# A graph attention layer on one core: where the transposes of the last stage stand among the projection matmuls

## The chip, the cores and the metric

The kernel runs on one core of one Trainium2 chip. The metric is the device time of one execution in microseconds. Engines are named as in the profile: PE is TensorE, PEld its weight loads, DVE is VectorE, ACT is ScalarE, POOL is GpSimd, SP is SyncE.

## The reference

A graph attention layer over 4096 nodes with 16 heads of 64 channels, followed by a residual and a layer norm. The adjacency matrix is sparse: about 8 neighbours per row.

```python
seq = (x @ W_seq).reshape(N, H, DH)                    # N=4096, H=16, DH=64
scores = leaky_relu(score1[:, :, None] + score2[:, None, :], 0.2)
attn = softmax(scores + (1 - adj) * -65500, axis=-1)
hidden = einsum('hij,jhd->ihd', attn, seq).reshape(N, 1024)
out = layernorm(x + elu(hidden @ W_out + b_out))
```

## The kernel before

The program has three parts. `project_search_sort` computes `seq`, finds each row's neighbours and sorts the rows by how many they have. `hard_rows` handles rows that fit nowhere. `gather_and_finish`, from 543 us of the span to its end, is the fused stage that the change touches; nothing before it changes.

`gather_and_finish` works on 32 tiles of 128 rows. Tile i has COUNT[i] neighbour slots, in the order in which tiles are handled: 4, 5 x3, 6 x4, 7 x4, 8 x5, 9 x4, 10 x3, 11 x3, 12, 13, 14, 18, 4; that is 271 slots in all. The document calls COUNT[i] K. The work of tile i is:

- POOL gathers one row of `seq` per partition for each slot into `near`, a ring of 19 slots (L1025). A gather waits until the slot that stood in its ring place 19 slots ago has been transposed: `slot_turned`. After the gathers of tile i POOL fetches the residual of tile i-1 (L1032), computes the inverse root of tile i-3 (L1038), which waits for DVE's variance of that tile (L1144), and stores tile i-5 (L1042).
- DVE computes the scores (L1084 to L1092), which need all gathers of the tile, ACT their exponent (L1255), DVE the weights (L1101 to L1105). Then DVE multiplies each slot by its weights (`weigh`, L1112) and counts up `weighted`.
- PE transposes each weighted slot in 8 pieces of 128x128 (`turn`, L1211), all slots of a tile adding up in the accumulator `accT`, of which there are two. The last piece of a slot counts up `slot_turned`.
- When the last slot of a tile is turned, ACT copies the accumulator to half precision (`high`, L1262), and DVE computes what that copy lost (`low`, L1119). In DVE's order `low(i-1)` stands between `weigh(i, 0)` and `weigh(i, 1)`; add_positive (L1126), add_negative (L1131) and norm (L1137 to L1144) of tile i-2 stand behind weigh 1, 2 and 3. The scores of tile i+1 stand ahead of the last weigh, its weights behind it.
- PE then projects the tile (`project`, L1233): 2 halves of 512 columns, each a bias matmul (L1227) and 24 matmuls of 128x512 in half precision. 16 of the 24 read `hT_hi`, so the first waits for `high`; the last 8 read `hT_lo` and wait for `low`. ACT reads each half out of PSUM (L1269, L1270).

The order on PE is written out by hand: while tile i is turned, tile i-1 is projected. After the 8 transposes of slot s comes the share of the 48 projection matmuls that belongs to that slot, 48/K of them. `project(i, first, last)` issues the matmuls with the numbers from first to last, and the bias matmul ahead of numbers 0 and 24.

Of the kernel before, what the change touches and what calls it, by code (L numbers as in the profile page):

```python
# [906 lines left out]
def gather_and_finish(nc, x, stage, w_hi, w_lo, b_out, seq_d, rec_d, out, identf, N, D, NT, KT, ROW):  # L907
# [7 lines left out]
    COUNT = [CAPS[T] for T in TILES]  # L915
# [4 lines left out]
    def ring(i, s):  # L920
        return (BASE[i] + s) % RING

    def use(i, s):
        return (BASE[i] + s) // RING
# [7 lines left out]
    with ExitStack() as ctx:  # L932
# [6 lines left out]
        def sem(name):  # L939
            return ctx.enter_context(nc.semaphore(name))  # L940
# [48 lines left out]
        slot_turned = sem("slot_turned")  # L989
# [12 lines left out]
        @block.sync  # L1002
        def _(sp):
            sp.dma_start(rec[:, :, :], rec_d.rearrange("(t p) r -> p t r", p=P)).then_inc(rec_in, 16)
            sp.dma_start(b_in[:, :], b_out.partition_broadcast(2)).then_inc(bias_in, 16)
# [60 lines left out]
        def _(dve):  # L1066
            steps = 0

            def offsets(i):
                T, par, K = TILES[i], i % 2, COUNT[i]  # L1070
                dve.tensor_tensor(offset[:, par, 0:K, :],
                                  masked[:, T, 0:K].rearrange("p (k o) -> p k o", o=1).broadcast_to([P, K, HEADS]),
                                  rec[:, T, R_S1:R_ALL].rearrange("p (o h) -> p o h", o=1).broadcast_to([P, K, HEADS]),
                                  ALU.add).then_inc(offset_ready, 1)

            def scores(i):
                nonlocal steps
                par, K = i % 2, COUNT[i]
                for s in range(K):
                    dve.wait_ge(near_in[ring(i, s)], 16 * (use(i, s) + 1))  # L1080
# [121 lines left out]

        @block.tensor
        def _(pe):
            def turn(i, s):
                par, n = i % 2, BASE[i] + s
                if s == 0 and i >= 2:
                    pe.wait_ge(hT_low, i - 1)
                pe.wait_ge(weighted, n + 1)
                for c in range(KT):  # L1210
                    mm = pe.matmul(accT[:, par, c, :], near[:, ring(i, s), c * P:(c + 1) * P], identf[:, :],  # L1211
                                   start=(s == 0 and c % 4 == 0), stop=(s == COUNT[i] - 1), is_transpose=True,
                                   skip_group_check=True)
                mm.then_inc(slot_turned, 1)

            def project(i, first, last):

                par = i % 2
                for m in range(first, last):
                    c, j = m // PER, m % PER  # L1220
                    if j == 0:
                        if m == 0:
                            pe.wait_ge(hT_high, i + 1)
                            pe.wait_ge(bias_made, 1)
                        if i >= 1:
                            pe.wait_ge(z_read, 2 * CH * (i - 1) + 2 * (c + 1))
                        pe.matmul(z_ps[:, c, :], lift[:, :], b_pair[:, c * 512:(c + 1) * 512], start=True, stop=False)  # L1227
                    if j == 2 * KT:
                        pe.wait_ge(hT_low, i + 1)
                    k = j // 2 if j < 2 * KT else j - 2 * KT  # L1230
                    part = w_lo if j < 2 * KT and j % 2 else w_hi
                    rows = hT_hi if j < 2 * KT else hT_lo
                    mm = pe.matmul(z_ps[:, c, :], rows[:, par, k, :], part[:, k, c * 512:(c + 1) * 512],  # L1233
                                   start=False, stop=(j == PER - 1))
                    if j == PER - 1:
                        mm.then_inc(z_done, 1)

            ALL = CH * PER
            for i in range(NT):
                K = COUNT[i]  # L1240
                for s in range(K):
                    turn(i, s)
                    if i >= 1:
                        project(i - 1, ALL * s // K, ALL * (s + 1) // K)
            project(NT - 1, 0, ALL)

        @block.scalar
# [80 lines left out]
```

## Time and profile before

| | us |
|---|---|
| median of 3 runs | 1232.8 (1230.38 to 1232.82) |
| profiled execution | 1235.18 |
| its span | 1233.1 |
| PE busy | 1061.9 (86%) |
| DVE busy | 917.3 (74%) |
| POOL busy | 842.4 (68%) |
| ACT busy | 377.9 (31%) |
| DMA engines, mean | 257 GB/s |

Spans and times of rows are those of the profiled execution, which took 1235.18 us with a span of 1233.1 us. The fused stage is all that runs after 543 us. Busy time of PE is a sum of modelled matmul durations that overlap, so the pace of PE is to be read from the distance between starts.

### The profile page before, as it was taken

The numbers are of one execution on the slowest core, as the hardware profiler recorded it, in microseconds if no ns is written. First come the engines' busy times: TensorE is split into PE (matmuls) and PEld (weight loads), VectorE is DVE, ScalarE is ACT, GpSimd is POOL, SyncE is SP. The second block draws the span as 40 slices with busy tenths as digits, with TensorE's granted clock in tenths as the row PEclk, the third lists the DMA queues.
The fourth block names the chain that finished last, engine by engine and source line by source line (L and its number), as shares of the span: only waits on it lengthen the run. The fifth ranks groups of instructions, "written<-read, shape, count | busy, mean of one in ns | idle before, by whom it ended". The sixth has DMA issues, their size and how long they took to land.

```text
span 1233.1 us, 17613 instructions
## 1 busy us (share of the span) xinstructions
PE 1061.9 (86%) x6888; PEld 708.7 (57%) x6888; DVE 917.3 (74%) x1387; ACT 377.9 (31%) x443; POOL 842.4 (68%) x474
## 2 busy tenths in 40 slices
PE   3999998999989418917999999999999999988692
PEld 1566665666656208915566666666666665655461
DVE  6977757777786059716889888988888889977762
ACT  4155645656641120034222222221212121111121
POOL 7939969999952700036578888888888888887501
PEclk9999998999999758968999999999999999999897
DMA  8458988999999583548577888888888889888501
GB/s 342 154 202 314 355 353 328 323 330 342 330 309 297 169 269 112 173 122 267 162 237 258 292 280 267 286 279 282 299 277 310 286 289 299 292 283 265 158 18 68
DMA packets 100899, 316.93 MB, mean 257 GB/s; under 512 B 11063, under 2 KB 44855, under 8 KB 96724
## 3 DMA queue, kind: packets, MB, share of 16 engines
q0 software_dynamic: 49376, 171.59, 42.3%
q1 hardware_dynamic: 41652, 110.45, 26.7%
q10 hardware_dynamic: 9792, 33.82, 7.1%
q8 instruction: 52, 0.85, 0.3%
q14 instruction: 27, 0.22, 0.1%
HBM read 271.52 MB, written 51.97 MB: 262 GB/s over the span
## 4 chain that ended last, share of the span: by engine, by line
PE 28%; DVE 14%; issue 7%; ACT 2%; DMA 2%; POOL 1%; DVEq 1%; SPq 0%; POOLq 0%
PE z_ps L1233 16%; PE accT L1211 12%; DVE near L1112 8%; DVE stage L1126 2%; DVE stage L1131 2%; DMA near<-seq_scratch,rec 2%; ACT hT_hi L1262 1%; PE z_ps L1227 1%; ACT near L1250 1%; DVEq L1138 1%; DVE stats L1137 1%; DMA b_two<-in_L_gnn_b_out_dram 1%; POOL near L1025 0%; POOL out_dram L1042 0%; DVE mv L1139 0%
## 5 line engine op out<-in xcount | busy, mean ns | idle before, releaser
L1025 POOL DMA_INDIRECT near<-seq_scratch,rec x271 | 378.3, 1396 | 104.3 <-issue 70.8
L1211 PE MATMUL accT<-identf,near 128*128 128x128 f32 x2168 | 287.0, 276 | 68.1 <-DVE near L1112 66.5
L1211 PEld LDWEIGHTS accT<-identf,near 128*128 128x128 f32 x2168 | 249.9, 142 | 139.3 <-DVE near L1112 100.0
L1112 DVE TENSOR_TENSOR near<-near,weight 128x1024 f32<-128x1024 f32 x271 | 322.7, 1218 | 1.1
L253 POOL TENSOR_TENSOR adj_in<-adj_in,number 128x4096 f32<-128x4096 f32 x32 | 283.2, 8894 | 31.4 <-DMA adj_in<-in_adj_dram 31.3
L529 PE MATMUL seq_ps<-w_hi,xT_hi 128*128 128x352 f16 (+1 forms) x736 | 230.3, 321 | 7.3 <-DVE w_lo L329 7.0
L529 PE MATMUL seq_ps<-w_lo,xT_hi 128*128 128x352 f16 (+1 forms) x736 | 230.1, 321 | 0.0
L1233 PE MATMUL z_ps<-w_out_hi,hT_hi 128*128 128x512 f16 x512 | 195.4, 382 | 0.0
L1233 PE MATMUL z_ps<-w_out_lo,hT_hi 128*128 128x512 f16 x512 | 194.7, 380 | 0.0
L356 DVE MAX8 cand<-adj_in 128x8 f32<-128x1024 f32 x128 | 147.3, 1213 | 19.6 <-POOL adj_in L253 19.1
L532 PE MATMUL seq_ps<-w_hi,xT_lo 128*128 128x352 f16 (+1 forms) x736 | 156.8, 320 | 0.0
L601 ACT ACTIVATE unused<-adj_in 128x4096 bf16<-128x4096 f32 x32 | 115.8, 3619 | 58.9 <-POOL adj_in L253 58.9
L1233 PE MATMUL z_ps<-w_out_hi,hT_lo 128*128 128x512 f16 x512 | 130.8, 380 | 0.0
L1269 ACT ACTIVATE stage<-z_ps 128x512 f32<-128x512 f32 x64 | 38.2, 597 | 289.5 <-PE z_ps L1233 289.2
L529 PEld LDWEIGHTS seq_ps<-w_hi,xT_hi 128*128 128x128 f16 x736 | 72.6, 99 | 50.7 <-DVE w_lo L329 8.5
L532 PEld LDWEIGHTS seq_ps<-w_hi,xT_lo 128*128 128x128 f16 x736 | 72.4, 98 | 43.0 <-issue 0.6
L529 PEld LDWEIGHTS seq_ps<-w_lo,xT_hi 128*128 128x128 f16 x736 | 72.5, 99 | 40.9 <-issue 0.3
L337 DVE TENSOR_TENSOR xT_lo<-xT_ps,xT_hi 128x1024 f16<-128x1024 f32 x32 | 39.2, 1224 | 69.0 <-ACT xT_hi L595 68.6
L1119 DVE SCALAR_TENSOR_TENSOR hT_lo<-accT,hT_hi 128x1024 f16<-128x1024 f32 x32 | 39.1, 1223 | 59.5 <-ACT hT_hi L1262 59.5
L1233 PEld LDWEIGHTS z_ps<-w_out_hi,hT_hi 128*128 128x128 f16 x512 | 50.1, 98 | 51.7 <-issue 15.5
L1038 POOL TENSOR_TENSOR rstd<-var,half 128x1 f32<-128x1 f32 x32 | 31.4, 982 | 68.6 <-DVE var L1144 68.2
L1233 PEld LDWEIGHTS z_ps<-w_out_hi,hT_lo 128*128 128x128 f16 x512 | 50.3, 98 | 43.8 <-issue 0.6
(185 smaller groups left out, 1097.1 us busy)
## 6 DMA issues: line engine op xcount, KB each, us to landing
adj_in<-in_adj_dram SPq DMA_DIRECT2D x32, 2048.0 KB, 10.3
seq_scratch<-blank SPq DMA_DIRECT2D x32, 520.0 KB
xin<-in_x_dram ACTq DMA_DIRECT2D x32, 512.0 KB, 10.0
values<-seq_scratch SPq DMA_DIRECT2D x4, 4096.0 KB, 15.0
seq_scratch<-seq ACTq DMA_DIRECT2D x28, 520.0 KB, 8.8
near<-seq_scratch,rec POOLq DMA_INDIRECT x271, 5.9
stage<-in_L_gnn_W_seq_dram SPq DMA_DIRECT2D x8, 512.0 KB, 10.7
stage<-in_L_gnn_W_out_dram SPq DMA_DIRECT2D x1, 4096.0 KB, 24.8
```

Source lines behind the costliest of these rows:

```text
L253: pool.tensor_tensor(adj_in[:, t % ADJS, :], adj_in[:, t % ADJS, :], number[:, :], ALU.mult).then_inc(is_numbered, 1)
L337: dve.tensor_tensor(xT_lo[:, buf, :, :].rearrange("p (b k) i -> p b k i", b=2), xT_ps[:, :, :, :], xT_hi[:, buf, :, :].rearrange("p (b k) ...
L356: mx = dve.max(cand[:, 0, 8 * q:8 * (q + 1)], adj_in[:, t % ADJS, q * QN:(q + 1) * QN])
L529: pe.matmul(seq_ps[:, par, c, 0:width], xT_hi[:, buf, k, :], part[:, k, c * width:(c + 1) * width], start=(k == 0 and part is w_hi), stop= ...
L532: mm = pe.matmul(seq_ps[:, par, c, 0:width], xT_lo[:, buf, k, :], w_hi[:, k, c * width:(c + 1) * width], start=False, stop=(k == KT - 1))
L601: act.activation(unused[:, :], adj_in[:, t % ADJS, :], ACT.Sign, accum_out=degree[:, t:t + 1]).then_inc(summed, 1)
L1025: pool.indirect_dma_start(near[:, ring(i, s), :], None, seq_d, bass.IndirectOffsetOnAxis(ap=rec[:, TILES[i], s:s + 1].bitcast(U32), axis=0 ...
L1112: dve.tensor_tensor(rows, rows, weight[:, i % 2, s, :].rearrange("p (h o) -> p h o", o=1).broadcast_to([P, HEADS, DH]), ALU.mult).then_inc ...
L1119: dve.scalar_tensor_tensor(hT_lo[:, par, :, :], accT[:, par, :, :], H_LIFT, hT_hi[:, par, :, :], ALU.mult, ALU.subtract).then_inc(hT_low, 1)
L1211: mm = pe.matmul(accT[:, par, c, :], near[:, ring(i, s), c * P:(c + 1) * P], identf[:, :], start=(s == 0 and c % 4 == 0), stop=(s == COUNT ...
L1233: mm = pe.matmul(z_ps[:, c, :], rows[:, par, k, :], part[:, k, c * 512:(c + 1) * 512], start=False, stop=(j == PER - 1))
L1269: act.activation(e[:, par, c * 512:(c + 1) * 512], z_ps[:, c, :], ACT.Exp, scale=Z_SCALE).then_inc(z_read, 1)
```

## The change

`turn` takes a function `between`, calls it after each of its 8 transposes, and hands it the number c of the piece. `slot_turned` is still counted up by the eighth piece. `between` issues the share of the projection that belongs to that piece: with steps = 8 K pieces in a tile, piece m gets the matmuls from 48 m // steps to 48 (m+1) // steps. Number and kind of all instructions and their waits stay the same; only the order on PE changes, within each slot.

```diff
-            def turn(i, s):
+            def turn(i, s, between):
 ...
-                mm.then_inc(slot_turned, 1)
+                    if c == KT - 1:
+                        mm.then_inc(slot_turned, 1)
+                    between(c)
 ...
             for i in range(NT):
-                K = COUNT[i]
-                for s in range(K):
-                    turn(i, s)
-                    if i >= 1:
-                        project(i - 1, ALL * s // K, ALL * (s + 1) // K)
+                steps = KT * COUNT[i]
+                for s in range(COUNT[i]):
+                    def between(c):
+                        m = KT * s + c
+                        if i >= 1:
+                            project(i - 1, ALL * m // steps, ALL * (m + 1) // steps)
+
+                    turn(i, s, between)
             project(NT - 1, 0, ALL)
```

## Rows read from the trace of the kernel before

**Rows 1.** Windows view: busy us per engine, TensorE clock, DMA share, GB/s.
```profile
600.00:700.00 100.00, 100.00 (x596) 61.74 (x595) 85.39 (x141) 27.73 (x44) 77.41 (x56) 1.00 0.78 250
850.00:900.00 50.00, 47.53 (x296) 30.05 (x294) 44.51 (x69) 10.37 (x16) 41.85 (x31) 1.00 0.88 298
1000.00:1050.00 50.00, 45.73 (x293) 30.38 (x293) 44.16 (x66) 9.34 (x14) 41.63 (x31) 1.00 0.89 295
```

**Rows 2.** Waits view, 557 to 1200 us: us in total, times, longest.
```profile
POOL near L1025 <- issue: 68.6, 224, 0.5
PE accT L1211 <- DVE near L1112: 66.5, 44, 28.2
DVE hT_lo L1119 <- ACT hT_hi L1262: 59.5, 29, 3.9
```

**Rows 3.** Timeline, one slot inside a tile of K=7: start us, duration us.
```profile
700.34 0.38 PE L1233 MATMUL z_ps<-w_out_lo,hT_hi 128*128 128x512 f16 x1
700.34 1.01 PEld L1211 LDWEIGHTS accT<-identf,near 128*128 128x128 f32 x8
700.56 1.04 PE L1211 MATMUL accT<-identf,near 128*128 128x128 f32 x8
...
701.32 0.10 PEld L1233 LDWEIGHTS z_ps<-w_out_hi,hT_hi 128*128 128x128 f16 x1
701.43 0.38 PE L1233 MATMUL z_ps<-w_out_hi,hT_hi 128*128 128x512 f16 x1
...
701.65 0.38 PE L1233 MATMUL z_ps<-w_out_lo,hT_hi 128*128 128x512 f16 x1
```

**Rows 4.** Timeline, from one tile of K=7 to the next.
```profile
712.90 1.04 PE L1211 MATMUL accT<-identf,near 128*128 128x128 f32 x8
...
713.78 1.67 PE L1233 MATMUL z_ps<-w_out_hi,hT_lo 128*128 128x512 f16 x7
713.98 1.02 ACT L1262 ACTIVATE hT_hi<-accT 128x1024 f16<-128x1024 f32 x1 [3.79 <-PE accT L1211]
715.03 1.22 DVE L1119 SCALAR_TENSOR_TENSOR hT_lo<-accT,hT_hi 128x1024 f16<-128x1024 f32 x1 [1.74 <-ACT hT_hi L1262]
...
715.29 1.04 PE L1211 MATMUL accT<-identf,near 128*128 128x128 f32 x8
...
716.26 0.39 PE L1227 MATMUL z_ps<-b_pair,lift 2*128 2x512 f16 x1
```

**Rows 5.** Timeline of PE, a tile of K=9: slots 1, 4 and 8.
```profile
888.12 1.09 PE L1211 MATMUL accT<-identf,near 128*128 128x128 f32 x8
...
895.59 1.09 PE L1211 MATMUL accT<-identf,near 128*128 128x128 f32 x8 [0.76 <-DVE near L1112]
...
904.09 1.04 PE L1211 MATMUL accT<-identf,near 128*128 128x128 f32 x8
```

**Rows 6.** Timeline of ACT and DVE around the same tile.
```profile
884.65 1.02 ACT L1262 ACTIVATE hT_hi<-accT 128x1024 f16<-128x1024 f32 x1 [4.47 <-PE accT L1211]
885.70 1.23 DVE L1119 SCALAR_TENSOR_TENSOR hT_lo<-accT,hT_hi 128x1024 f16<-128x1024 f32 x1 [2.33 <-ACT hT_hi L1262]
...
886.85 1.22 DVE L1112 TENSOR_TENSOR near<-near,weight 128x1024 f32<-128x1024 f32 x1
...
905.17 1.02 ACT L1262 ACTIVATE hT_hi<-accT 128x1024 f16<-128x1024 f32 x1 [4.54 <-PE accT L1211]
```

**Rows 7.** Timeline of DVE and POOL: variances and the roots that need them.
```profile
815.39 1.54 POOL L1038 TENSOR_TENSOR rstd<-var,half 128x1 f32<-128x1 f32 x1 [0.93 <-DVE var L1144]
...
979.30 0.14 DVE L1144 TENSOR_SCALAR var<-mv 128x1 f32<-128x1 f32 x1
...
981.55 0.66 POOL L1038 TENSOR_TENSOR rstd<-var,half 128x1 f32<-128x1 f32 x1
...
1071.41 0.14 DVE L1144 TENSOR_SCALAR var<-mv 128x1 f32<-128x1 f32 x1
...
1081.78 0.58 POOL L1038 TENSOR_TENSOR rstd<-var,half 128x1 f32<-128x1 f32 x1
```

**Rows 8.** Waits view, 1050 to 1200 us.
```profile
DVE score L1084 <- DMA near<-seq_scratch,rec: 22.7, 4, 11.5
POOL near L1025 <- PE accT L1211: 18.7, 17, 7.0
```

## The prediction

> **What bounds the kernel now.** Only the fused stage is touched, so I read the windows view of it first, then who waits for whom, then the timeline of one tile from each regime.
>
> Between 600 and 700 us PE is busy the whole time at a granted clock of 1.00 [rows 1]: tiles of K=5 to 7 are bound by PE. The clock is at its upper level (2.4 GHz) with the transposes in bursts, so it has nothing to give back there or in the later windows. From K=8 on PE has gaps (47.53 of 50 us, then 45.73), DVE has some too, and yet no engine is idle for long. That is a loop through several engines. Two waits show it: PE waits for DVE's weighing, 66.5 us in total (28.2 of it the start of the stage), and DVE waits for ACT's copy of the accumulator, 59.5 us over 29 tiles [rows 2].
>
> The loop, read in a tile of K=9 [rows 5, 6]. The last slot's transposes start at 904.09; eight take 0.87 us (below), so the eighth starts at 904.85. ACT's copy starts at 905.17, 0.32 later, and takes 1.02. DVE's low starts 0.03 behind it (885.70 after a copy at 884.65), the weigh behind it starts 1.15 later, takes 1.22, and PE's slot 1 starts 0.05 after it (888.12). Sum from eighth transpose to slot 1: 0.32+1.02+0.03+1.15+1.22+0.05 = 3.79. From slot 1 to slot 4 is 895.59-888.12 = 7.47, paced by DVE (PE idles 0.76 there). From slot 4 to slot 8 PE works without a gap, 904.09-895.59 = 8.50, and the last slot needs 0.76 to its eighth transpose. 3.79+7.47+8.50+0.76 = 20.52; the copies stand 905.17-884.65 = 20.52 apart. The loop is the period of this tile, with nothing left over.
>
> A third bound is POOL. Between two gathers it shows only its issue time, 68.6/224 = 0.31 us, and with that added it is full: 41.85+31x0.31 = 51.5 in a window of 50 [rows 1, 2]. Its inverse root is tied to DVE's variance: at 815.39 it waits for it, at 981.55 it comes 2.1 us after the variance is there, at 1081.78 10.2 us after [rows 7]. So POOL is led by DVE up to about K=10 and goes at its own pace behind that, and DVE then waits for gathers, 22.7 us in four waits [rows 8].
>
> **The change part by part.**
>
> *PE's own work: nothing.* 2168 transposes and 1600 projection matmuls stay. In a burst transposes start 0.87/8 = 0.109 apart (700.56 to 701.43); a projection takes 0.216 (701.43 to 701.65); the step from projection to transpose is 0.22 (700.34 to 700.56, the f32 weight load beginning under the projection); the step from the last transpose to a projection is 0.11 (the f16 load starts at 701.32, the matmul at 701.43) [rows 3]. Both kinds of step exist already and cost no more than the streams themselves. A transpose between two projections is those two steps back to back, so I take 0.109 for it. Not shown is a lone transpose. Bounds: at worst its own load and the next one are both exposed, at least 0.10 more [rows 3], at best it streams like a quarter of a 512-column matmul, 0.054, which is 0.055 less. The adjacent steps are the nearest rows, and I take them.
>
> *The last slot: the accumulator is complete later.* Before, the eighth transpose came 0.76 behind the first. Now the slot's projections stand between them. Numbers follow from the division: before the last piece of a tile come floor(48(8K-1)/8K) = 47 projections (46 for K=5), and floor(48(K-1)/K) of them belong to earlier slots. That leaves 5 for K=8 and 9, 4 for K=10 and 11, 3 for K=12 to 14, 2 for K=18. In the loop of K=8 to 11 each adds 0.216, and nothing in the loop shrinks: slot 1 still starts when DVE is done, slots 4 to K-1 hold the same PE work. So +1.08 per tile at K=8, 9 and +0.87 at K=10, 11.
>
> *The hand-over to the next tile: PE's cover is gone.* In K=7 the eighth transpose starts at 712.90+0.76 = 713.66, the copy ends at 715.00, and the first matmul that needs it, the bias, starts at 716.26, behind 7 projections and 8 transposes [rows 4]. The copy was covered by 1.2 us. Now only one projection and one or two transposes stand there: 0.109+0.216+0.22+0.10 (the bias matmul's own extra step, 716.26 against 715.29+0.87) = 0.64. The bias can start at 713.98+1.02+0.06 = 1.40 after the eighth transpose. Stall 0.76. For K=6, one transpose ahead of the bias: 0.87. For K=5, two projections behind the last transpose and one transpose: 0.65. These tiles are bound by PE, so each stall is time. 11 hand-overs: 3x0.65+3x0.87+5x0.76 = 8.4 us. For K=7 the lengthened loop is 3.79+7.47, then 4.76 for slots 4 and 5 (16 transposes, 14 projections), then 2.06 (0.76 and 6 projections) = 18.08, about PE's period plus stall, so the terms don't add there. For K of 8 and more PE still reaches slot 1 before DVE's 3.79 is up, and the stall costs nothing on top.
>
> *Sum up to POOL's region:* 8.4 + 9x1.08 (K=8, 9) + 0.87 (first K=10) = 19.0. POOL's margins there, 0 to 2.1 us, are used up within two tiles, so it follows DVE.
>
> *Behind it the growth is absorbed.* From K=10 on POOL's pace decides: it fell behind by 8.1 us (2.1 to 10.2) over four tiles, against at most 0.87 a tile that DVE loses. Five more terms of 0.87 shorten DVE's waits for gathers (22.7 us) instead of adding. POOL arrives late by what it was held, 18.7; I take off 1.5, since DVE's pauses make gathers a little faster (estimate; they average 1.40 us and vary with what DVE does). Then the ring is the limit: 17 gathers wait for slot_turned [rows 8], which comes 3 projections later, 0.65. Along that chain (tiles of K=13, 14, then 18) I count 0.65 four times less 0.15, 2.4. The last tile is bound by PE again: hand-over 0.87, and behind its last transpose 12 projections used to cover the copy, now 2: 1.40-0.54 = 0.86. Together 1.7.
>
> Total 18.7-1.5+2.4+1.7 = 21.3, taken as 21. The profiled execution of 1235.2 becomes 1256; the median, 2.4 lower, 1232.8+21 = **1254**.
>
> What could pay for it? PE waits for DVE at the first transpose of each slot, and the same work stands between two such waits. Waiting PE gets nothing new to do.
>
> **The rivals.**
>
> *A. Faster: the burst is bound by its weight loads.* The eight f32 loads of a burst take 1.01 us, 0.13 each, which is more than the spacing of 0.109 [rows 3]. If loads set the burst's pace, a load under a projection is hidden, and a transpose would cost 0.054. Seven in eight transposes gain 0.055: 0.38 per slot. The 67 slots of K=5 to 7 give 26 us, less 8.4 of stalls. But POOL can't follow: 77.41+56x0.31 = 94.8 of 100 us at 600 to 700, and full later [rows 1], so some 8 us remain: 1225. Against it: the f16 load of the next projection starts only with the transpose before it, and the projection 0.11 later. Even a short transpose is followed by that load. It decides only if the load for the projection can start earlier than shown.
> The Trainium skill (TensorE: Matmul & The Clock Gate, Weight-path perf modes) says that the fast weight load doesn't apply to FP32 weights, which speaks for such a burst; the 1.01 us against 0.87 is compatible with it, the 0.11 at the end speaks against a gain.
>
> *B. Absorbed: about +9.* POOL's lateness could carry more than I give it: if its margin were not used up by the hold at K=8 and 9, only the early 8.4, less POOL's margin, and the tail would remain, 8.4-2.1+1.7+1 = 9: 1242. For it: POOL is full from 850 us. Against it: its root at 815.39 waits for DVE.
>
> *C. Dearer: both costs add, and transitions aren't free.* If the stall at the hand-over adds to the longer loop also for K of 8 and more, 15 x 0.8 = 12 more: 1266. If every transpose also exposed a load (the upper bound above), 7 in 8 of 2168 by 0.10 would be 190 us; I give that end 0.01, and leave it out of the range.
>
> *D. No change:* if PE filled the later completion with slack I do not see. The loop that closes to 0.00 us leaves little room.
>
> **How the numbers follow.** Forecast 0.68, B 0.12, C 0.10, A 0.06, D 0.04. The forecast's own range is 1248 to 1260 (the 1.5 and 2.4 uncertain by their own size, and 0.1 in the 1.40 at each hand-over). The range for 8 in 10 runs from 1241, which takes in B, to 1264. What the measurement can tell from no change is 0.2%, 2.5 us. A is faster, with a small share of D: 0.07; D 0.04 for the same; the rest is slower, 0.89.
>
> **What would show it.** Right: projection to transpose to projection in 0.22 and 0.11; ACT's copies 18.1 apart at K=7 (17.3 before) and 21.6 at K=9; a new PE wait of about 0.8 us at L1227 for ACT's copy; DVE's wait for the copy, 59.5 us before, up by some 20; DVE's waits for gathers after 1050 us cut from 22.7 to under 20; the clock still 1.00. Wrong: a lone transpose at another step than 0.11, or copies at K=9 still 20.5 apart. If the steps hold and the end moves by less than 12 us, POOL's part was misread.

## The result and the profile after

The changed kernel takes 1261.8 us (median of 4 runs, 1261.3 to 1262.8) against 1231.6 us before: the ratio is 1.0252, 95% interval 1.0226 to 1.0278, so it is 30 us slower. Forecast were 21 us and 1254 us; 1261.8 lies above the forecast's own range of 1248 to 1260 and inside the range of 1241 to 1264 for 8 in 10 runs. The span of the profiled execution went from 1233.1 to 1259.2 us, 26.1 us; its fused stage, ahead of which nothing was changed, began earlier (first copy of the accumulator at 561.44 against 564.32 us), so that the stage itself grew by 29.0 us.

The first thing to read is what did not change. Windows view of the changed kernel, the columns of [rows 1]:

```profile
600.00:700.00 100.00, 96.36 (x574) 66.86 (x573) 82.37 (x138) 23.88 (x38) 67.59 (x52) 1.00 0.71 237
850.00:900.00 50.00, 45.95 (x284) 32.23 (x282) 39.39 (x60) 10.44 (x17) 40.12 (x30) 1.00 0.83 276
1000.00:1050.00 50.00, 45.11 (x286) 32.08 (x285) 42.67 (x59) 10.04 (x16) 38.29 (x30) 1.00 0.87 284
```

The granted clock is 1.00 in all three, as before. PE, DVE and POOL get less done in each window: PE issues 574 matmuls in the first where it issued 596. PE and DVE are busy for less time as well, so somebody waits longer. One row of the page, the first of these two, misleads here:

```profile
L1211 PE MATMUL accT<-identf,near 128*128 128x128 f32 x2168 | 486.9, 277 | 70.3 <-DVE near L1112 69.1
L1025 POOL DMA_INDIRECT near<-seq_scratch,rec x271 | 361.5, 1334 | 117.0 <-issue 69.0
```

The busy time of the transposes rose from 287 to 487 us at the same mean of one (277 ns, 276 before). In a row their pipelined durations overlap and are counted once; one that stands apart counts whole. The timeline shows the pace, at the hand-over from one tile of K=7 to the next:

```profile
718.22 0.27 PE L1211 MATMUL accT<-identf,near 128*128 128x128 f32 x1
...
718.33 0.38 PE L1235 MATMUL z_ps<-w_out_hi,hT_lo 128*128 128x512 f16 x1
...
718.54 0.27 PE L1211 MATMUL accT<-identf,near 128*128 128x128 f32 x1
...
718.65 0.38 PE L1235 MATMUL z_ps<-w_out_hi,hT_lo 128*128 128x512 f16 x1
...
718.85 1.02 ACT L1267 ACTIVATE hT_hi<-accT 128x1024 f16<-128x1024 f32 x1 [4.71 <-PE accT L1211]
718.87 0.38 PE L1211 MATMUL accT<-identf,near 128*128 128x128 f32 x2
...
719.91 1.23 DVE L1119 SCALAR_TENSOR_TENSOR hT_lo<-accT,hT_hi 128x1024 f16<-128x1024 f32 x1 [2.66 <-ACT hT_hi L1267]
...
719.93 0.39 PE L1229 MATMUL z_ps<-b_pair,lift 2*128 2x512 f16 x1 [0.68 <-ACT hT_hi L1267]
...
721.05 1.22 DVE L1112 TENSOR_TENSOR near<-near,weight 128x1024 f32<-128x1024 f32 x1
...
722.10 0.56 PE L1211 MATMUL accT<-identf,near 128*128 128x128 f32 x2
```

A lone transpose costs 0.11 (718.22 to 718.33), the projection before the next one 0.21 (to 718.54), the steps that [rows 3] had at the ends of a burst. The eighth transpose starts at 718.54. Behind it stand one projection and two transposes of the next tile, then the bias matmul starts at 719.93, 1.39 after the eighth transpose, having waited for ACT's copy. In [rows 4] 2.6 us lay between the two, all of them filled with work.

Waits view of the changed kernel, 557 to 1225 us (total, times, longest):

```profile
DVE hT_lo L1119 <- ACT hT_hi L1267: 90.0, 30, 5.0
...
POOL near L1025 <- issue: 66.9, 214, 0.9
PE accT L1211 <- DVE near L1112: 41.1, 50, 8.4
POOL near L1025 <- PE accT L1211: 39.2, 46, 7.2
...
PE z_ps L1229 <- ACT hT_hi L1267: 18.5, 27, 0.8
```

DVE waits for the copy 90.0 us, 59.5 before [rows 2]; PE has a new wait for it, 0.8 at most, 18.5 in all. PE's wait for DVE, 66.5 before, held the 28.2 us ahead of the stage's first transpose, which here end before the window; without them it was 38.3, now 41.1. In the tiles of K=9 the copies stand 21.59 us apart, 20.52 before [rows 6]:

```profile
898.96 1.02 ACT L1267 ACTIVATE hT_hi<-accT 128x1024 f16<-128x1024 f32 x1 [5.54 <-PE accT L1211]
920.55 1.02 ACT L1267 ACTIVATE hT_hi<-accT 128x1024 f16<-128x1024 f32 x1 [5.61 <-PE accT L1211]
```

The same distance in every regime, before, changed and as forecast:

| K | before | changed | forecast |
|---|---|---|---|
| 5 | 15.57 | 16.22 | 16.22 |
| 6 | 16.45 | 17.31 | 17.32 |
| 7 | 17.32 | 18.25 | 18.08 |
| 8 | 19.00 | 20.08 | 20.08 |
| 9 | 20.52 | 21.60 | 21.60 |
| 10 | 22.04 | 22.90 | 22.91 |
| 11 | 23.34 | 24.21 | 24.21 |

### The profile page after: what moved, and what is told of

Read it like the earlier page. It is cut to its first block, busy times and chain, and to the rows that moved or that the text cites. A ratio compares the mean times of both kernels' runs of the same rounds, so it can differ in the third digit from the quotient of the medians.

```text
span 1259.2 us, 17613 instructions
## 1 busy us (share of the span) xinstructions
PE 1068.4 (85%) x6888; PEld 744.9 (59%) x6888; DVE 917.6 (73%) x1387; ACT 375.4 (30%) x443; POOL 836.1 (66%) x474
## 4 chain that ended last, share of the span: by engine, by line
PE 30%; DVE 13%; issue 7%; ACT 3%; DMA 2%; POOL 1%; DVEq 1%; SPq 0%; POOLq 0%
PE z_ps L1235 17%; PE accT L1211 12%; DVE near L1112 7%; ACT hT_hi L1267 2%; DVE stage L1131 2%; DVE stage L1126 2%; DMA near<-seq_scratch,rec 2%; PE z_ps L1229 1%; DVEq L1138 1%; DVE stats L1137 1%; ACT near L1255 1%; POOL near L1025 1%; DMA b_two<-in_L_gnn_b_out_dram 0%; POOL out_dram L1042 0%; DVE mv L1139 0%
## 5 line engine op out<-in xcount | busy, mean ns | idle before, releaser
L1211 PE MATMUL accT<-identf,near 128*128 128x128 f32 x2168 | 486.9, 277 | 70.3 <-DVE near L1112 69.1
L1025 POOL DMA_INDIRECT near<-seq_scratch,rec x271 | 361.5, 1334 | 117.0 <-issue 69.0
L1211 PEld LDWEIGHTS accT<-identf,near 128*128 128x128 f32 x2168 | 301.9, 142 | 162.1 <-DVE near L1112 99.0
L1112 DVE TENSOR_TENSOR near<-near,weight 128x1024 f32<-128x1024 f32 x271 | 322.9, 1219 | 1.1
L1235 PE MATMUL z_ps<-w_out_hi,hT_lo 128*128 128x512 f16 x512 | 177.3, 382 | 0.0
L1119 DVE SCALAR_TENSOR_TENSOR hT_lo<-accT,hT_hi 128x1024 f16<-128x1024 f32 x32 | 39.2, 1225 | 96.6 <-ACT hT_hi L1267 96.6
L1038 POOL TENSOR_TENSOR rstd<-var,half 128x1 f32<-128x1 f32 x32 | 37.4, 1168 | 91.4 <-DVE var L1144 91.1
L1267 ACT ACTIVATE hT_hi<-accT 128x1024 f16<-128x1024 f32 x32 | 32.8, 1024 | 158.9 <-PE accT L1211 158.8
```

Of the source, the lines that this page charges most:

```text
L1025: pool.indirect_dma_start(near[:, ring(i, s), :], None, seq_d, bass.IndirectOffsetOnAxis(ap=rec[:, TILES[i], s:s + 1].bitcast(U32), axis=0 ...
L1112: dve.tensor_tensor(rows, rows, weight[:, i % 2, s, :].rearrange("p (h o) -> p h o", o=1).broadcast_to([P, HEADS, DH]), ALU.mult).then_inc ...
L1119: dve.scalar_tensor_tensor(hT_lo[:, par, :, :], accT[:, par, :, :], H_LIFT, hT_hi[:, par, :, :], ALU.mult, ALU.subtract).then_inc(hT_low, 1)
L1267: act.activation(hT_hi[:, par, :, :], accT[:, par, :, :], ACT.Copy, scale=H_LIFT).then_inc(hT_high, 1)
```

## The experiments

The theory: a transpose costs the same wherever it stands; the 30 us come from the last slot of each tile (accumulator complete later) and from the first (the copy no longer covered), and the ring passes delays on. Rivals: a price per interleaved transpose; the hand-over stall alone; POOL's pace. Times are beside runs of the kernel before on the same chip.

**1. Which slot.** The changed kernel with only the last slot's transposes in a row (e1), and the opposite, only the last slot interleaved (e2). The condition shown is that of e1:

```diff
-                    turn(i, s, between)
+                    if s < COUNT[i] - 1:            # e2: s == COUNT[i] - 1;  e3: s > 0
+                        turn(i, s, between)
+                    else:
+                        turn(i, s, lambda c: None)
+                        if i >= 1:
+                            project(i - 1, ALL * s // COUNT[i], ALL * (s + 1) // COUNT[i])
```

> The changed kernel, but the last slot of each tile has its 8 transposes in a row again, the other slots stay interleaved. Theory (completion and hand-over): the cost sits in the last slot. The accumulator is complete on time, 1.3 to 1.7 us of projections cover the copy again, and what is left is that slot_turned of the other slots comes up to 1.1 us later, which only the ring feels: +0 to +3 us over before; copies 17.3 apart at K=7 and 20.5 at K=9. Rival (lone transposes or the steps between the two kinds of matmul cost something): 7 of 8 slots are still interleaved, so about 26 of the 30 us stay.

Measured: 1234.3 against 1232.3, ratio 1.0021 (1.0004 to 1.0039), +2 us. All slots but the last interleaved, and the copies stand 17.32 apart at K=7, where PE is the bound, and 20.52 at K=9, as in the kernel before:

```profile
710.62 1.02 ACT L1272 ACTIVATE hT_hi<-accT 128x1024 f16<-128x1024 f32 x1 [3.78 <-PE accT L1211]
727.94 1.02 ACT L1272 ACTIVATE hT_hi<-accT 128x1024 f16<-128x1024 f32 x1 [3.77 <-PE accT L1211]
...
881.28 1.02 ACT L1272 ACTIVATE hT_hi<-accT 128x1024 f16<-128x1024 f32 x1 [4.47 <-PE accT L1211]
901.80 1.02 ACT L1272 ACTIVATE hT_hi<-accT 128x1024 f16<-128x1024 f32 x1 [4.54 <-PE accT L1211]
```

> The other half: the kernel before, with only the last slot of each tile interleaved. Theory: nearly the whole cost returns, +26 to +30 us, with copies 18.2 apart at K=7 and 21.6 at K=9. Rival (cost per transpose): an eighth of it, +4 us.

Measured: 1256.9 against 1232.3, ratio 1.0189 (1.0171 to 1.0207), +24.6 us; K=9 at 21.60, K=7 at 18.24. The price per transpose falls: some seven eighths of the interleaving cost 2 us, the rest 25. The 24.6 is a little under the 26 expected, since in e2 the first slot is in a row as well; the next run says what that is worth. Where the 2 us of e1 lie is not shown: in its profiled execution the stage is no longer than before.

**2. Late completion or uncovered copy.** The changed kernel with the first slot in a row (e3, condition in the diff above).

> The changed kernel with the first slot of each tile in a row again: 8 transposes stand between the hand-over and the bias matmul, so its wait for the copy falls from about 0.8 us to 0.1, while the accumulator is complete as late as in the changed kernel. Theory (two separate costs, the hand-over counts only where PE is the bound, the late completion where the loop through ACT and DVE is): the K=5 and 6 tiles go back to 15.6 and 16.5 (before 15.57 and 16.44), K=7 stays at 18.1, K=8 to 11 stay as changed (20.1, 21.6, 22.9, 24.2); the time falls by 5 to 7 us from the changed kernel, to about +24. Rival (the hand-over stall is what costs, everywhere): 31 x 0.8 = 24 us come back and +6 remain.

Measured: 1258.8, ratio 1.0211 (1.0193 to 1.0230), +26.5 us, so 3 to 4 us came back where 5 to 7 were expected. K=5 went back to 15.63 and K=8 to 11 stayed, as said, but K=6 came only to 16.97. Its timeline shows why:

```profile
663.94 0.27 PE L1211 MATMUL accT<-identf,near 128*128 128x128 f32 x1
...
665.33 0.39 PE L1229 MATMUL z_ps<-b_pair,lift 2*128 2x512 f16 x1
...
667.72 0.33 PE L1211 MATMUL accT<-identf,near 128*128 128x128 f32 x1 [0.17 <-DVE near L1112]
```

From the eighth transpose (663.94) to slot 1 of the next tile (667.72) it takes 3.78 us, the sum 3.79 of the prediction. PE now waits there for DVE's weigh: with the hand-over stall gone (0.7 us in all is left of the 18.5), the loop is next. The rival (the stall costs everywhere, 24 us come back) falls. The last slot costs 24.6 and the slots between first and last some 2 (e3 against e2). The first slot costs the remaining 3 to 4 only beside an interleaved last slot: in e1 it is interleaved too, and all slots but the last cost 2 together.

**3. Open the loop.** Behind the last slot the copy, DVE's low and weigh 1 follow one another. If low stands behind weigh 1, weigh 1 is out of that loop.

```diff
                 weigh(i, 0)
-                if i >= 1:
-                    low(i - 1)
                 weigh(i, 1)
+                if i >= 1:
+                    low(i - 1)
```

> The changed kernel, with DVE's low(i-1) behind weigh(i, 1) instead of ahead of it. The copy is as late as before, but DVE has a weigh to do meanwhile, and slot 1 of the next tile no longer waits for the copy and for low. Theory: the loop of K=8 to 11 opens, the later completion costs nothing there, and PE's own work and its hand-over stall decide: copies 19.1 apart at K=8, 20.0 at K=9 or POOL's pace, K=5 to 7 as in the changed kernel. POOL's pace then rules from K=8 on, so the total is +6 to +14 over before. Rival (late completion doesn't matter, the hand-over stall of PE does everywhere): nothing changes, +29.

Measured on the changed kernel: 1239.6, ratio 1.0048 (1.0029 to 1.0066), +7 us instead of +30. Two lines in DVE's order take back three quarters of the loss. K=5 and 6 stay as in the changed kernel (16.2, 17.3), and K=7 is 18.07, that of before and one hand-over stall of 0.75. K=8 is 18.94 (19.1 expected), K=9 20.46:

```profile
891.28 1.02 ACT L1267 ACTIVATE hT_hi<-accT 128x1024 f16<-128x1024 f32 x1 [5.54 <-PE accT L1211]
911.74 1.02 ACT L1267 ACTIVATE hT_hi<-accT 128x1024 f16<-128x1024 f32 x1 [5.62 <-PE accT L1211]
```

I had expected 20.0, or POOL's pace. It is the old loop less one weigh, 21.60-1.14 = 20.46; K=10 fits too (22.90-1.13 = 21.77). So the loop is still closed, one member shorter.

**4. The same edit without the change.**

> The kernel before with DVE's low(i-1) behind weigh(i, 1). In the changed kernel this edit shortened each loop by exactly one weigh (21.60 to 20.46 at K=9, 22.90 to 21.77 at K=10). Theory (the loop last slot, copy, low, weigh is what bounds K of 8 and more before the change too): copies 18.2 apart at K=8 (PE's own work; 19.0 before), 19.4 at K=9 (20.52), 20.9 at K=10 (22.04), unless POOL's pace is longer. POOL was full there, so most of the 15 us that these periods give is lost again as waits for gathers: -3 to -8 us in all. Rival (before the change, PE or DVE alone bound these tiles): no change in the periods, 0.

Measured: 1219.4 against 1232.9, ratio 0.9884 (0.9844 to 0.9923), -13.5 us, faster than both kernels. The periods came nearly as said at K=8 to 10 (18.19, 19.60, 20.92), the total better than the -3 to -8: up to the first K=11 tile the gain was 11.7 us (from a shift of +1.2 to -10.5 in the copies). POOL kept up that far, its gathers taking 1347 ns on average instead of 1396, so POOL at 51.5 of 50 us in a window was no floor there. The periods of K=11 were 22.21, 22.56 and 24.74 (before 23.34): in the last two DVE waited for gathers, 2.5 and 4.0 us, and nothing more was gained.

**5. The ring.** All four kernels with `RING = 21` instead of 19.

> The changed kernel with a ring of 21 slots instead of 19. In it POOL waits for slot_turned from 1014 us on, two tiles of K=11 earlier than in the kernel before. Theory (these waits are why POOL's late pace absorbed little of the delay): they vanish, DVE's waits for gathers at the K=12 to 18 tiles fall, and the time falls by 5 us or more below the changed kernel's, relative to what the same ring gives the kernel before (e7). Rival (POOL's own pace sets the end): the same gain for both kernels.

> The kernel before with a ring of 21 slots. Its first ring waits are at 1101 us, and a gather wait of 11.5 us at the K=18 tile hangs on them. Theory: -3 to -6 us. Rival (POOL's own pace): under 1 us.

Measured: the changed kernel 1255.9, ratio 1.0181 (1.0141 to 1.0222), 6 us below its time with 19 slots, or 7 with each beside its own runs of before; the kernel before 1233.2, ratio 1.0003 (0.9980 to 1.0026), no gain. With 21 slots in both kernels the change costs 23 us, not 30. Waits view, 1000 to 1200 us, of the kernel before, which has 19 slots (DVE's waits for gathers are the 22.7 us of [rows 8]):

```profile
POOL near L1025 <- PE accT L1211: 21.4, 26, 7.0
```

of the changed kernel with 19:

```profile
POOL near L1025 <- PE accT L1211: 34.4, 30, 7.2
DVE score L1084 <- DMA near<-seq_scratch,rec: 20.8, 4, 11.1
```

and of the changed kernel with 21:

```profile
POOL near L1025 <- PE accT L1211: 13.8, 23, 3.2
DVE score L1084 <- DMA near<-seq_scratch,rec: 9.3, 2, 8.3
```

The change made POOL wait 13 us more for free places, and DVE's waits for gathers hardly fell; two more places take away 21 us of the one and 11.5 of the other. The expectation for the kernel before (-3 to -6) missed: within the stage its last copy came 2.4 us sooner, but the stage's first copy came later (567.3 against 564.3 us). Of these 3 us the larger ring costs 1.9. ACT clears every place of the ring once, and the clears stand ahead of the first copy, 9 of them before:

```profile
555.42 8.73 ACT L1250 ACTIVATE near<-zero 128x1040 f32<-128x1040 f32 x9
...
564.32 1.02 ACT L1262 ACTIVATE hT_hi<-accT 128x1024 f16<-128x1024 f32 x1
```

and 11 with the larger ring:

```profile
556.49 10.64 ACT L1250 ACTIVATE near<-zero 128x1040 f32<-128x1040 f32 x11
...
567.32 1.02 ACT L1262 ACTIVATE hT_hi<-accT 128x1024 f16<-128x1024 f32 x1
```

From POOL's first gather to the first copy it takes 20.2 to 20.7 us in the eight kernels with 19 places and 22.2 to 22.5 in the four with 21. The rest of the 3 us lies ahead of the first gather, which starts anywhere from 538 to 545 us in these profiles.

> Both: low(i-1) behind weigh(i, 1), and the ring of 21 slots, in the order of PE of the kernel before. Theory: the edits act at two bounds in turn, the loop up to K=11 and the ring behind it; together they give more than each alone, -8 to -14 us. Rival (POOL's pace is the floor): no better than the better of the two alone.

Measured: 1220.1, ratio 0.9886 (0.9841 to 0.9930), the same as e5. Inside the stage the last copy was 2.9 us sooner than in e5, and the first copy 4 us later, 1.7 of it between the first gather and that copy; the sum of the two edits that the theory gave did not come.

**6. Limits of the remedy.**

> The kernel before with DVE's low(i-1) behind weigh(i, 2). With low behind weigh(i, 1) (e5) the K=10 and 11 tiles still had the period of the loop, 20.9 and 22.2, which is one weigh less than before. Theory (loop): it opens by another weigh and an add_positive, and PE's own work is left: 19.2 at K=9, 20.1 at K=10, 21.0 at K=11, if the gathers come in time; POOL had little left in e5 (DVE waited for gathers in 14 of the tiles from K=8 on), so at most 3 us below e5. Rival (PE now waits for low in the middle of a tile, at the 17th projection matmul): slower than e5 by 1 to 5 us.

Measured: 1234.0, ratio 1.0019 (0.9998 to 1.0039), some 15 us slower than e5: both views missed. PE never waited for low. DVE did, for something else, in its timeline at K=9:

```profile
880.24 2.36 DVE L1112 TENSOR_TENSOR near<-near,weight 128x1024 f32<-128x1024 f32 x2
885.15 1.23 DVE L1126 TENSOR_TENSOR stage<-stage,pos 128x1024 f32<-128x1024 f32 x1 [2.56 <-ACT pos L1270]
886.29 1.22 DVE L1112 TENSOR_TENSOR near<-near,weight 128x1024 f32<-128x1024 f32 x1
887.43 1.22 DVE L1119 SCALAR_TENSOR_TENSOR hT_lo<-accT,hT_hi 128x1024 f16<-128x1024 f32 x1
```

Once low is gone from ahead of it, add_positive is the next in DVE's order that needs ACT: it wants the reads of the second half of z, which stand behind the copy in ACT's order. DVE waits for those instead (66.2 us over 30 tiles), and only 1.4 us after the copy's end, at 885.15, can it go on. The loop grew.

> The changed order of PE with both remedies: low(i-1) behind weigh(i, 1) and the ring of 21 slots. Theory: the late completion is harmless in the loop (as in e4, +6 over before) and in the ring; left is the hand-over stall of PE. Beside e8, the same with PE's order of before (-13 us), it still is slower by the hand-over stalls and one weigh of loop: 10 to 20 us above e8, 0 to +6 over before. Rival (with slack on both sides the order on PE doesn't matter): within 3 us of e8.

Measured: 1236.8, ratio 1.0036 (1.0009 to 1.0063), 4 us over before and some 17 over e8. With both remedies PE's order still has its price, as the theory says; that the order no longer matters is refuted.

## Why the prediction was right or wrong

Right in the direction, in where the cost arises and in six of seven periods; the total was forecast a third too small, and one step failed: that the growth behind the first tile of K=10 is absorbed.

- *PE's own work: nothing.* Confirmed: 0.11 and 0.21 in the timeline, and e1, where most transposes are interleaved and K=7 keeps its 17.32. Rival A, a burst bound by its weight loads, falls with it. A lone transpose with its load hidden under a projection still takes 0.11: either its own stream or the next load fills that time, and no run here tells which. The Trainium skill (TensorE: Matmul & The Clock Gate, Weight-path perf modes) says that FP32 weights don't get the fast load; the page of the profile agrees, with 142 ns for an f32 load and 98 to 100 for an f16 one. Hiding that load still gained nothing.
- *The last slot.* Confirmed to 0.01 us at K=8 to 11, 1.08 and 0.87 per tile; e4 shows that it is the loop which makes them count.
- *The hand-over.* Right at K=5 and 6 (0.65, 0.86); at K=7 0.93 instead of 0.76. I had held the longer loop for no addition there because its sum, 18.08, was about that of PE. In the timeline PE, stalled once at the bias matmul, starts the last transpose of slot 0 at 722.10, and the first of slot 1 has to wait again, for DVE's weigh that ends at 722.27. In e4, where that weigh no longer waits for the copy, K=7 is 18.07: the second wait was the missing 0.17. The copy, low and weigh take 3.8 us whatever PE does, and PE catches up with them by waiting twice, while in the slots behind it its own work is the longer part.
- *The sum up to K=10.* 19.0 was forecast, 20.2 measured at the copy of the first K=10 tile. The hand-overs of K=7 carry 0.7 of the difference. The rest is a term that I left out: a copy is late not only by the stalls but once by the projections that now stand ahead of its last transpose, and the stage's first copy has none. It shows in the first tile with projections, whose copy comes 19.25 us after the first instead of 17.44, 1.8 more where a stall of 0.65 was counted.
- *Behind it the growth is absorbed.* This step failed. I held POOL at its own pace from K=10 on, 18.7 us late less 1.5 (why 18.7 and not the 19.0 of the sum, the prediction doesn't say), and counted nothing for the later tiles of K=10 and 11. All five added their 0.87: the copies were 20.2 us late at the first K=10 tile and 24.5 at the last of K=11, and the sign that I had named, DVE's waits for gathers after 1050 us under 20, did not come (20.8). POOL's inverse root of tile 21 came 19.5 us late (both counted from the stage's first copy), but that of tile 26 came 25.3 us late. POOL's gathers did become faster, by 62 ns each, 17 us over the stage, more than I took off; but from K=11 on its ring was full. The timeline of POOL in the changed kernel has the first long ring waits at 1014 us, in the tiles of K=11:

```profile
1014.51 1.76 POOL L1025 DMA_INDIRECT near<-seq_scratch,rec  x1 [1.14 <-PE accT L1211]
...
1038.71 1.77 POOL L1025 DMA_INDIRECT near<-seq_scratch,rec  x1 [1.20 <-PE accT L1211]
...
1062.92 1.76 POOL L1025 DMA_INDIRECT near<-seq_scratch,rec  x1 [1.28 <-PE accT L1211]
```

  Before, the first was at 1101 us. I counted ring waits only for K of 13 and more, where the trace of before had them, and not those that the delay itself would make. At the copy of the K=18 tile the forecast was 18.7-1.5+2.4 = 19.6 us late; it was 27.8 with 19 places. With 21 places in both kernels it was 23.0 (20.6 against the kernel before with 19), so the ring carries 4.8 of the miss of 8.2. Of the other 3.4 the cause is not isolated: with 21 places too the five tiles added all of their growth, and behind them the delay hardly fell (23.5 at the last K=11 tile, 23.0 at K=18).
- *The tail.* 1.7 forecast, 1.2 measured: from the copy of the K=18 tile to the end it takes 49.4 us, 48.2 before.
- *The rivals.* B (+9, more absorbed) went the wrong way. C (both costs add) names 1266, near the 1262 measured, but by a mechanism that isn't there: at K=8 to 11 the two costs don't add, the periods being those forecast without the stall. D did not happen.

## What to carry to other kernels

Spreading the members of a group between other work keeps an engine's own time and delays the last member; ask who waits for the last one, and lay the group's final part in one piece. In a loop through several engines find the sum that closes to the measured period: a member taken out, as the weigh of DVE here (1.14 of 21.60 us in e4), comes off the period one to one until another wait takes the last place, as it did at K=8 and 9 in e5 and at once in e9. An engine that looks full may be full because of what its neighbours do; and a ring that was just large enough turns a delay of its consumer into one of its producer. A larger ring has its own price where it is set up (1.9 us here).

## What the runs showed of the hardware

- POOL's indirect gathers take 1.0 us or up to 2.0, and their mean differs between kernels with the same 271 gathers: 1396 ns before, 1334 in the changed kernel, 1312 in e4. The long ones go with DVE's work: in the trace of before each of the 86 gathers above 1.8 us ran for more than half of its time beside a weigh or an addition of DVE (L1112, L1126, L1131), and the 26 beside an idle DVE took 0.99 to 1.02 us. Not every gather beside such work is long, and no run varied DVE's work alone.
- Hidden or not, a weight load made no difference: f32 transposes of 128x128 and f16 matmuls of 128x512 alternate without any loss, 0.11 and 0.21 us from start to start, at the granted clock of 1.00.
